# The vertical stencil behind attention: from TensorE matmuls to GpSimd adds, with eight consecutive rows to a partition

### Which function is being tuned?

```python
    x = x + attn(rigid_transform(x, fside_Bx2_0, condB_angle), WQ, ..., bO)
    def cond2(y, zX, zY, zR):
        yp_x = jnp.pad(y, ((0, 0), (0, 0), (1, 1)), mode='reflect')
        lap_x = yp_x[:, :, :-2] - 2.0 * y + yp_x[:, :, 2:]
        yp_y = jnp.pad(y, ((0, 0), (1, 1), (0, 0)), mode='reflect')
        lap_y = yp_y[:, :-2, :] - 2.0 * y + yp_y[:, 2:, :]
        return zX * lap_x + zY * lap_y + zR * y * (1.0 - y)
    x = x + ffn(cond2(x, condB_zX, condB_zY, condB_zR), W_router, ..., b2)
    # ffn: logits = u @ W_router + b; top 2 of 8; h = relu(u @ W1[e] + b1[e]); y = h @ W2[e] + b2[e]
```

### What does the change do?

A partition now holds eight consecutive rows: `x1[p, 8b + i]` is row 8p + i. The row over and under lies in the same partition, but for the first and last of the eight. Those two come by four transfers for each batch (`bring_edges`, started by ScalarE's queue) into `lap_y`. GpSimd adds the rows over and under into `lap_y`, behind its column-wise part; VectorE's `react` takes that in a third pass, in place of the pass that read the matmuls' result from PSUM. The "lap" steps and their five matrices are gone. The load of x and the store of `results` follow the new layout. "attend" picks its rows from z_t with a stride of 8, so each needs both halves of z; in batch 1 all four now stand behind `("sum", 0, 2 * NG - 1)` and `("turn_z", 0, 1)`. The steps are spread anew over attention and the first tiles.

```diff
--- before.py
+++ after.py
@@ -108,8 +108,11 @@
 ROW = D + 4
-ROW_ORDER = (2, 3, 0, 1)
-LAP_ORDER = (3, 2, 1, 0)
+
+ROW_ORDER = (3, 0, 1, 2)
+
+REACT_AT = {(NG + 1, 6): 3, (NG + 1, 7): 0, (NG + 1, 9): 1, (NG + 1, 11): 2}
+REACT_BEHIND = {("first", 1): 3, ("x", 2): 0, ("second", 0): 1, ("h", 1): 2}
@@ -117,7 +120,7 @@
 CONST_PARTS = [("sheared", JB), ("row", SB), ("identity", P), ("mask_qk", P), ("mask_kq", P), ("before", P),
-               ("lap_mid", P), ("lap_first", P), ("lap_last", P), ("lap_prev", P), ("lap_next", P),
+               ("line", SB),
                ("experts", E), ("tiles", SLOT_TILES), ("column", D), ("ones", P), ("partition", 1), ("rows", 1)]
@@ -128,12 +131,6 @@
     eye = np.eye(P)
-    second = np.eye(P, k=1) + np.eye(P, k=-1) - 2 * eye
-    first, last = second.copy(), second.copy()
-    first[1, 0] = 2
-    last[P - 2, P - 1] = 2
-    prev, nxt = np.zeros((P, P)), np.zeros((P, P))
-    prev[P - 1, 0] = nxt[0, P - 1] = 1
     part = {
@@ -141,7 +138,7 @@
         "before": p[:, None] < p[None, :],
-        "lap_mid": second, "lap_first": first, "lap_last": last, "lap_prev": prev, "lap_next": nxt,
+        "line": SB * p[:, None] + np.arange(SB)[None, :],
         "experts": np.broadcast_to(np.arange(E), (P, E)),
@@ -363,6 +360,8 @@
         lap_x = region(ARENA - SB * D)([SB, D])
+
+        lap_y = [region(at_)([SB, D]) for at_ in (ARENA - 2 * SB * D, (NG - 1) * HG * S)]
         du_rows = warped_words[:].rearrange("p (i d) -> p i d", d=ROW)
@@ -433,6 +432,8 @@
         beside = sem("beside")
+        over = sem("over")
+        edges_in = sem("edges_in")
         reacted = sem("reacted")
@@ -491,11 +492,10 @@
-        ROUTE_PLAN = ([("lap", i) for i in LAP_ORDER] + [("turn_du", LAP_ORDER[0]), ("turn_du", LAP_ORDER[1])]
-                      + [(what, LAP_ORDER[k]) for k in range(2) for what in ("logits", "turn_du_next")]
-                      + [("logits", LAP_ORDER[2]), ("logits", LAP_ORDER[3]), ("rank", 0)])
-        ROUTE_PLAN = [("turn_du", LAP_ORDER[LAP_ORDER.index(i) + 2]) if what == "turn_du_next" else (what, i)
-                      for what, i in ROUTE_PLAN]
+        ROUTE_PLAN = [("turn_du", ROW_ORDER[0]), ("turn_du", ROW_ORDER[1])]
+        for k_ in range(SB // 2):
+            ROUTE_PLAN += [("logits", ROW_ORDER[k_])] + [("turn_du", i_) for i_ in ROW_ORDER[k_ + 2:k_ + 3]]
+        ROUTE_PLAN.append(("rank", 0))
@@ -528,10 +528,10 @@
                 if n == NG + 1:
-                    for (what, i), s in zip(ROUTE_PLAN[0:4], (6, 8, 9, 11)):
+                    for (what, i), s in zip(ROUTE_PLAN[0:2], (10, 11)):
                         at[s].append((what, i, 0))
                 if n == NG + 2:
-                    for (what, i), s in zip(ROUTE_PLAN[4:13], (1, 2, 3, 4, 5, 6, 7, 8, 10)):
+                    for (what, i), s in zip(ROUTE_PLAN[2:9], (1, 2, 3, 4, 5, 6, 9)):
                         at[s].append((what, i, 0))
@@ -541,14 +541,14 @@
         LAST_USES = FIRST_USE + sum(len(uses) for at in ATTENTION for uses in at)
-        LAST_PLAN = ([("attend", i, 1) for i in ROW_ORDER[0:2]] + [("sum", 0, 2 * NG - 1), ("turn_z", 0, 1)]
-                     + [("attend", i, 1) for i in ROW_ORDER[2:4]] + [(what, i, 1) for what, i in ROUTE_PLAN])
+        LAST_PLAN = ([("sum", 0, 2 * NG - 1), ("turn_z", 0, 1)] + [("attend", i, 1) for i in ROW_ORDER]
+                     + [(what, i, 1) for what, i in ROUTE_PLAN])
         LAST_RING = [6, 7]
-        EARLY = [("x", 0, 3), ("first", 0, 1), ("x", 1, 0), ("h", 0, 2), ("first", 1, 2), ("x", 2, 0), ("second", 0, 2),
-                 ("h", 1, 2), ("first", 2, 2), ("x", 3, 0), ("second", 1, 2), ("h", 2, 1), ("first", 3, 1), ("x", 4, 0),
-                 ("second", 2, 0), ("h", 3, 1), ("first", 4, 0), ("x", 5, 0), ("second", 3, 0), ("h", 4, 0),
+        EARLY = [("x", 0, 3), ("first", 0, 1), ("x", 1, 0), ("h", 0, 2), ("first", 1, 0), ("x", 2, 0), ("second", 0, 2),
+                 ("h", 1, 2), ("first", 2, 2), ("x", 3, 0), ("second", 1, 2), ("h", 2, 0), ("first", 3, 1), ("x", 4, 0),
+                 ("second", 2, 0), ("h", 3, 0), ("first", 4, 0), ("x", 5, 0), ("second", 3, 0), ("h", 4, 0),
                  ("first", 5, 0), ("x", 6, 0), ("second", 4, 0), ("h", 5, 0), ("first", 6, 0), ("x", 7, 0),
@@ -691,7 +691,7 @@
             sp.dma_start(x1[:].rearrange("p (b i) d -> p b i d", b=NB),
-                         x.rearrange("b (i p) d -> p b i d", p=P)).then_inc(x1_in, 16)
+                         x.rearrange("b (p i) d -> p b i d", p=P)).then_inc(x1_in, 16)
             clear_pairs(0)
@@ -708,7 +708,7 @@
                 sp.wait_ge(x1_ready, SB * (b + 1))
-                sp.dma_start(results[P + b * S:P + (b + 1) * S].rearrange("(i p) d -> p i d", p=P),
+                sp.dma_start(results[P + b * S:P + (b + 1) * S].rearrange("(p i) d -> p i d", p=P),
                              x1[:, b * SB:(b + 1) * SB]).then_inc(base_stored, 16)
@@ -1006,6 +1006,11 @@
                     neighbours(g_, b, i, beside)
+                pool.wait_ge(edges_in, 64 * (b + 1))
+                for i in ROW_ORDER:
+                    for row in (2 * i, 2 * i + 1):
+                        y, sides = lap_y[b][:, row], [x1[:, b * SB + near] for near in (row - 1, row + 1) if 0 <= near < SB]
+                        g_.tensor_tensor(y, sides[0], sides[1] if len(sides) == 2 else y, ALU.add).then_inc(over, 1)
@@ -1195,6 +1200,14 @@
+            def bring_edges(b):
+
+                top, end = b * SB, (b + 1) * SB - 1
+                for row, to, source, own in ((0, slice(1, P), slice(0, P - 1), end), (0, slice(0, 1), slice(0, 1), top + 1),
+                                             (SB - 1, slice(0, P - 1), slice(1, P), top),
+                                             (SB - 1, slice(P - 1, P), slice(P - 1, P), end - 1)):
+                    act.dma_start(lap_y[b][to, row], x1[source, own]).then_inc(edges_in, 16)
+
             def weigh(b):
@@ -1205,6 +1218,8 @@
                         scale(0, s - 1)
+                        if s == 2:
+                            bring_edges(0)
                     if n == NG + 2 and s == 10:
@@ -1237,6 +1252,8 @@
                         scale(1, ROW_ORDER.index(use[1]))
+                        if use[1] == ROW_ORDER[1]:
+                            bring_edges(1)
                     elif use[0] == "rank":
@@ -1374,24 +1391,13 @@
                 elif what == "attend":
-                    pe.wait_ge(z_turned, 2 * b + (1 if i >= 2 else 2))
+                    pe.wait_ge(z_turned, 2 * b + 2)
                     for k in range(2):
-                        at_ = (2 * i + k) * P
-                        ins = t_.matmul(bank[:, k * D:(k + 1) * D], z_t[0:DH + 1, at_:at_ + P], wo_rows[:],
+                        ins = t_.matmul(bank[:, k * D:(k + 1) * D],
+                                        z_t[0:DH + 1].rearrange("d (p i) -> d i p", i=SB)[:, 2 * i + k], wo_rows[:],
                                         start=True, stop=True)
-                elif what == "lap":
-
-                    read("attend", ROW_ORDER[1] if i == SB // 2 - 1 and ROW_ORDER[0] == i - 1 else ROW_ORDER[-1])
-                    for k in range(2):
-                        r = 2 * i + k
-                        terms = [("lap_first" if r == 0 else "lap_last" if r == SB - 1 else "lap_mid", r)]
-                        terms += [("lap_prev", r - 1)] if r else []
-                        terms += [("lap_next", r + 1)] if r < SB - 1 else []
-                        for m, (name, row) in enumerate(terms):
-                            ins = t_.matmul(bank[:, k * D:(k + 1) * D], const(name), x1[:, b * SB + row],
-                                            start=m == 0, stop=m == len(terms) - 1)
                 elif what == "turn_du":
-                    read("lap", i)
+                    pe.wait_ge(reacted, b * SB // 2 + ROW_ORDER.index(i) + 1)
                     for part in range(2 * DC):
@@ -1400,7 +1406,7 @@
                         for c in range(DC):
-                            ins = t_.matmul(bank[:, r * E:(r + 1) * E], du_t[LAP_ORDER.index(i) % 2][:, r, c], wr_cols[:, c],
+                            ins = t_.matmul(bank[:, r * E:(r + 1) * E], du_t[ROW_ORDER.index(i) % 2][:, r, c], wr_cols[:, c],
                                             start=c == 0, stop=c == DC - 1)
@@ -1782,7 +1788,9 @@
                     v.tensor_scalar(z_cols[:, 3], z_cols[:, 2], -1.0, None, ALU.mult).then_inc(z_ready, 1)
-                    v.scalar_tensor_tensor(out=z_cols[:, 4], in0=z_cols[:, 0], scalar=-2.0, in1=z_cols[:, 2],
+                    steps.do(v.scalar_tensor_tensor(out=z_cols[:, 4], in0=z_cols[:, 0], scalar=-2.0, in1=z_cols[:, 2],
+                                                    op0=ALU.mult, op1=ALU.add))
+                    v.scalar_tensor_tensor(out=z_cols[:, 4], in0=z_cols[:, 1], scalar=-2.0, in1=z_cols[:, 4],
                                            op0=ALU.mult, op1=ALU.add).then_inc(z_ready, 1)
@@ -1804,8 +1812,6 @@
```

(22 more changed lines are left out.)

### What did one profiled run look like?

How to read it: one execution, slowest core, us unless ns; L and a number is a source line. 1 busy time by engine, 2 the same in 40 slices (tenths; PEclk the granted TensorE clock), 3 DMA queues, 4 the chain that set the end, 5 groups by cost and what they waited for, 6 DMA issues and landing times.

```text
span 992.0 us, 13623 instructions
## 1 busy us (share of the span) xinstructions
PE 738.9 (74%) x4035; PEld 441.0 (44%) x4035; DVE 509.7 (51%) x1052; ACT 361.2 (36%) x912; POOL 312.0 (31%) x292
## 2 busy tenths in 40 slices
PE   0540211835788889888999959997779999999993
PEld 0440111431333434443454414774557777766663
DVE  6446555767658664767777722655323333333331
ACT  0222333362566635363645635120212222222220
POOL 1114444886788623001100061106211111112121
PEclk9875555776999999999999968999799999999997
DMA  7998887888753027979210034857669999899961
GB/s 233 299 266 305 296 299 249 301 289 244 217 200 110 3 83 247 333 230 357 84 45 1 2 129 148 272 180 224 200 212 307 300 290 287 273 371 330 296 186 16
DMA packets 136206, 216.13 MB, mean 218 GB/s; under 512 B 10357, under 2 KB 102058, under 8 KB 135978
## 3 DMA queue, kind: packets, MB, share of 16 engines
q1 hardware_dynamic: 114808, 150.78, 46.6%
q0 software_dynamic: 16784, 61.51, 20.0%
q10 hardware_dynamic: 4546, 3.08, 1.0%
HBM read 160.87 MB, written 56.37 MB: 219 GB/s over the span
## 4 chain that ended last, share of the span: by engine, by line
PE 55%; DVE 15%; DMA 9%; issue 8%; ACT 4%; another core or an unknown queue 3%; POOL 2%; SPq 1%; ACTq 0%; POOLq 0%; DVEq 0%
PE psum L1503 13%; PE psum L1487 13%; DVE arena L1734 7%; PE psum L1428 6%; PE psum L1442 5%; PE psum L1257 5%; PE psum L1494 3%; DMA arena<-table,tap_col 3%; DMA table<-arena 2%; DMA arena<-qk_rows 2%; ACT arena L1180 2%; POOL arena L881 2%; PE psum L1391 1%; PE psum L1270 1%
## 5 line engine op out<-in xcount | busy, mean ns | idle before, releaser
L1180 ACT ACTIVATE arena<-psum 128x512 f32<-128x512 f32 (+3 forms) x384 | 171.7, 492 | 148.5 <-PE psum L1447 96.6
L1734 DVE TENSOR_REDUCE arena<-psum 128x2 f32<-128x1024 f32 (+2 forms) x192 | 176.3, 955 | 71.9 <-PE psum L1263 56.4
L1229 ACT ACTIVATE arena<-psum,b_cols 128x128 f32<-128x128 f32 x312 | 84.9, 383 | 272.3 <-PE psum L1494 250.7
L1503 PE MATMUL psum<-arena 128*128 128x256 f32 x624 | 146.8, 390 | 15.0 <-ACT arena L1229 15.0
L1487 PE MATMUL psum<-arena 128*128 128x512 f32 x312 | 144.1, 605 | 1.9 <-issue 1.8
L1442 PE MATMUL psum<-arena 99*128 99x512 bf16 (+3 forms) x384 | 117.1, 343 | 27.3 <-ACT arena L1180 19.8
L1503 PEld LDWEIGHTS psum<-arena 128*128 128x128 f32 x624 | 119.6, 196 | 32.3 <-issue 16.5
L1257 PE MATMUL psum<-arena 96*128 96x512 bf16 (+3 forms) x384 | 108.1, 347 | 32.8 <-DMA arena<-qk_rows 15.6
L2050 DVE COPY arena<-psum 128x1024 f32<-128x1024 f32 x39 | 47.8, 1225 | 99.0 <-PE psum L1487 96.0
L1428 PE MATMUL psum<-arena 128*32 128x512 f32 (+3 forms) x768 | 86.5, 524 | 0.5 <-ACT arena L1180 0.5
L1026 POOL DMA_INDIRECT results<-arena,home x23 | 36.4, 1581 | 157.0 <-DVE arena L2070 101.6
(11 more groups left out here) (215 smaller groups left out, 981.9 us busy)
## 6 DMA issues: line engine op xcount, KB each, us to landing
arena<-L_ffn_W SPq DMA_DIRECT2D x78, 1024.0 KB, 5.7
pairs_x<-zeros SPq DMA_DIRECT2D x4, 4160.0 KB, 25.5
arena<-qk_rows SPq DMA_DIRECT2D x16, 768.0 KB, 7.4
table<-arena SPq DMA_DIRECT2D x20, 384.0 KB, 11.3
qk_rows<-arena SPq DMA_DIRECT2D x16, 384.0 KB, 5.9
arena<-pairs_x SPq DMA_DIRECT2D x39, 130.0 KB, 6.4
qk_rows<-arena SPq DMA_DIRECT2D x16, 256.0 KB, 6.0
padded<-arena SPq DMA_DIRECT2D x2, 1328.0 KB
```

The lines of the kernel that those rows point to most:

```text
L1180: nc.scalar.activation(probs[at % 2][h][:, q0:512], banks[turn % SCORE_BANKS][:, q0:512], ACT.Exp, scale=DH ** -0.5).then_inc(exp_done, 1)
L1229: ins = nc.scalar.activation(hidden_t[:, f], banks[3 + f // 4][:, (f % 4) * P:(f % 4 + 1) * P], ACT.Relu, bias=b1_cols[:, bass.ds(e, 1), f])
L1503: ins = t_.matmul(banks[5][:, 0:D], hidden_t[:, f], w2_slot[u][:, f], start=f == 0, stop=f == FC - 1)
L1734: return v.reduce_max(part[:, 2 * pair:2 * pair + 2, qb], psum[:, first:first + 2, 0:keys], AX_X)
```

### What were the times without the change?

| | |
|---|---|
| time, median of 3 runs (lowest, highest) | 993.34 us (986.09, 994.62) |
| the profiled execution's own time | 994.21 us |
| its span | 992.0 us |
| TensorE matmul busy | 738.9 us (74%) |
| VectorE busy | 509.7 us (51%) |
| ScalarE busy | 361.2 us (36%) |
| GpSimd busy | 312.0 us (31%) |
| granted TensorE clock, mean | 0.885 |
| GpSimd's column-wise adds (L831, 8 of them) | 8.3 us |

### What did the forecast say?

TensorE was taken as the limit in both batches' stencil stretches, with VectorE close behind in batch 0. 993.3 less 8 (batch 0) and 6.5 (batch 1) gave about 979 us; predicted 980 us, range 969 to 992.

### Did it help?

The kernel now needs 3.5% more time.

The kernel after takes 1026.91 us (median, 1023.0 to 1034.95); the ratio to the kernel before is 1.0353, 95% interval 1.0318 to 1.0388. The kernel before took 993.9 us (median of ten runs), so the change costs about 33 us, where 980 us was forecast. One run of the kernel before took 1928 us and stays out of the ratio; the quotient of the two medians is 1.033.

What follows compares the result with a forecast made beforehand.

Steps and rivals of the forecast that it cites:

- the edge transfers should land before GpSimd's adds of the rows over and under: Both batches: edge transfers leave after the second of four attend steps and should land before GpSimd's adds; no duration given.
- The way to a slower kernel that the forecast named: Batch 1: late GpSimd adds and edge transfers hold VectorE ahead of tiles' copies; about 1004 us, slower by over 1% 0.07.
- Batch 0: 8 of the matmuls' 9.8 us: Batch 0's stretch, 490 to 530 us: dropping 44 stencil matmuls gains 8 of 9.8 us, as VectorE is close behind.
- Batch 1: 9.8 us less, and 3 us of idle for the second half of z: Batch 1's stretch, 606 to 677 us: matmuls save 9.8 us, TensorE idles some 3 us before its first tile; 6 to 7 left.
- VectorE has as many passes as before: Stencil in both batches: VectorE's pass that read PSUM now reads what GpSimd adds, so the count of passes stays.
- GpSimd's eight adds: Each batch: eight adds of 256 columns, 0.5 to 0.6 us each, while TensorE has the first two tiles to work on.
- The 20.96 us behind the scatters: The chain's wait for a queue while GpSimd issues batch 1's scatters: should come earlier, not shrink; counted as nothing.

### Why was the prediction wrong?

The forecast was 980 us, from 8 us gained in batch 0's stencil and 6.5 in batch 1's; the kernel took 1026.9 us against 993.9 us.

The main cause is in the edge transfers, the four transfers of each batch that bring the first and last row's neighbours from other partitions. Two of the four move 127 rows; started by ScalarE they run at 22 GB/s, through what looks like one of 16 DMA engines. Without the edge transfers the kernel took 1002.4 us, so they cost 24.6 of the 33 us; with the 127 rows cut into 112 and 15 they landed in 2.2 us and the kernel took 1006.3 us.

- **The step that failed: the edge transfers should land before GpSimd's adds of the rows over and under.** It had no duration behind it: I took four small transfers as cheap by their bytes. GpSimd waited for them until 14 us after they were started in batch 0 and 27 us in batch 1, where they shared the DMA with the tiles' weights (0.02 MB of them moved in 4 us, against 0.09 MB in batch 0). In batch 1 VectorE stood 17.64 us for GpSimd's adds, and TensorE's first transposes of the term came 44.5 us behind the first tile's start, where they come 27.0 us behind it without the transfers.
- **What starting them costs ScalarE** was no term of the sum. One start took up to 12.96 us in batch 1, where starts with the 127 rows cut took 0.55 to 0.91 us. ScalarE's four starts held it 15.6 us; the first tile's ReLU came after them, and TensorE idled 10.85 us. In batch 0 they held it 7.9 us and TensorE idled 6.88 us, while VectorE never waited for the late rows; with GpSimd as the starter batch 0's stretch, from ahead of its stencil to the first tile, took 123.9 us, as without transfers (124.2 us), against 133.0 us with ScalarE as the starter.
- **The way to a slower kernel that the forecast named** was late edges, with VectorE standing for them ahead of the tiles' copies, and that happened in batch 1. It was priced at 1004 us with a chance of 0.07 for any loss over 1%, on the terms that batch 0's gain stays and ScalarE stays free, and neither did.
- **Batch 0: 8 of the matmuls' 9.8 us.** Mis-sized. Taking 72 of the 88 matmuls out of the kernel before made it 12.5 us faster by the medians, but by the profile batch 0's stretch gave only 3.6 of its 7.9 us. In the new layout it gave none: without the edge transfers this stretch took 124.2 us where it had taken 122.9 us. A TensorE that is busy 37.79 of 40.00 us isn't thereby the only limit; with 6.4 us of its work gone the two steps with the stencil shortened by 0.7 us, and dropping 3 us of VectorE's passes by another 4.7 us, of which 1.5 us came with a higher granted clock of TensorE.
- **Batch 1: 9.8 us less, and 3 us of idle for the second half of z.** The idle was right: with the edge transfers gone TensorE stands 0.44, 1.82 and 0.92 us around those steps, 3.2 us. What was missed is that the transposes of `du` then wait for VectorE's three passes, 0.88, 2.33 and 0.98 us by that run's timeline, and the logits 0.83 us for its copy. The stretch took 121.7 us against 120.3 us before.
- **VectorE has as many passes as before.** That is true by count (its busy time from the first to the tenth tile is 55.34 us before, 57.08 us without the transfers), but a pass that TensorE waits for isn't the same as one that waits for TensorE.
- **GpSimd's eight adds**, estimated at 4 to 5 us, took 5.3 us in batch 0 and 5.7 in batch 1 with the transfers gone: a little more than said.
- **The 20.96 us behind the scatters** were left out of the sum, as coming earlier but not shrinking. Without the edge transfers, from the scatter's first piece to the end takes 321.5 us where it took 319.2 us: nothing to gain there, as assumed. The scatters didn't come earlier either: 184.7 us behind the point ahead of batch 0's stencil, against 184.0 us.

What stays open: without the edge transfers the kernel is 7.7 us slower than before. Its profile and that of before are 12 us apart, and 9 of these lie ahead of the stencil. 7.3 of the 9 are there already when VectorE takes attention's first reciprocals (294.6 against 287.3 us), and of the change only a small VectorE operation and the shorter table of constants lie that early; the load of x comes at 394 us in the kernel before. The table at its old size changed nothing (1003.0 us). In batch 1 ScalarE's being held and the late landing weren't separated by a run: by the trace the landing ended last, 4.47 us after the work that ScalarE had delayed, but the runs with the rows cut and with GpSimd as the starter each took away both.

### What carries over to other kernels?

A shift by one partition makes a transfer of 127 rows. From ScalarE's queue here that was 22 GB/s and over 10 us; cut into 112 and 15 rows it landed in 2.2 us, and uncut from GpSimd's queue in 2.2 and 5.3 us. Look at the issuing engine's own queue, not only at when the data lands.

Before counting an engine's freed time as gained, remove that work alone and see what the stretch gives back: here 3.6 of 7.9 us in one place and 6.95 of 7.9 in the other by one profile, where TensorE was busy 37.79 of 40.00 and 68.39 of 71.00 us.

An engine that works in a fixed order pays for a late operand with everything behind it; a transfer's landing time belongs in the sum with a number, or the step in the order that waits for it belongs later.

### What did the runs show of the hardware?

- Starting a transfer can block the engine that starts it. In batch 1 three of ScalarE's four starts took 0.65 to 1.23 us and the fourth, for a single row behind the two transfers of 127, took 12.96 us; in batch 0 the fourth took 5.39 us. With the 127 rows cut into 112 and 15, all twelve starts took 0.55 to 0.91 us each. What in the queue makes the fourth start wait wasn't looked into.
- The same 127 rows from GpSimd's queue landed in 2.2 us, and in 5.3 us beside other transfers at 383 GB/s; from ScalarE's they took over 10 us with the DMA nearly empty, and 27 us beside the weights' transfers.
- Idle time on TensorE was paid twice: the second product's 16 matmuls of 256 columns took 6.08 us right behind the idle 10.85 us, where the same group takes 3.62 us in the run without transfers, at 644.43 us. The granted clock tells why, at the lower of its two levels (1.2 GHz, 0.50 of full) in the first row and at the upper (2.4 GHz) in the second; the first is the kernel after, the second the kernel without transfers:

```profile
663.55:667.50 3.95, 3.95 (x9) 3.16 (x10) 0.00 (x0) 1.30 (x2) 0.00 (x0) 0.50 0.07 23
644.43:648.05 3.62, 3.62 (x18) 2.85 (x16) 3.55 (x4) 0.00 (x0) 2.96 (x4) 1.00 0.94 349
```

The mean granted clock from the first to the tenth tile was 0.80 of full with the transfers and 0.86 without.
